# Per-batch 64x64 products as four array tiles side by side, in place of a block-diagonal weight

## What was changed

Each batch gets a product of its own with 64 rows, 64 stationary columns (64 features of x) and 64 moving columns (the matrix). Its rows (partitions 0 to 63 or 64 to 127) and the partitions of its output place it on one of four 64x64 tiles of the array. The two batches of a pair write two different banks, so two `t` share two banks: bank `MIX_FIRST + j` holds the batches of parity j. The banks become two large tensors, so that one access of ScalarE or VectorE reads a `t` out of two banks. The conversions go in the order t = 0, 2, 1, 3, and from the third on `y_hi` waits for the `y_lo` that reads the same two banks. `mix_done` is raised by 2 after each second `t`. The waits of the steady mix (inputs, and now the whole of the last hidden tile) move in front of the last of the four down products of tile 8. The zero fill of `mixw` and its semaphore go.

```diff
-    MIX_BANKS = (2, 3, 0, 1)
+    W = TOK // 2
+    MIX_FIRST = (2, 0)
+    Y_ORDER = (0, 2, 1, 3)
...
-        mixw = sb("mixw", [P, PAIRS, P], F32)
+        mixw = sb("mixw", [P, PAIRS, C], F32)
...
+        banks = ctx.enter_context(nc.psum_tensor("banks", [P, 4, TOK], F32))
+        bank = [banks[:, n, :] for n in range(4)]
+        accs = ctx.enter_context(nc.psum_tensor("accs", [P, KD, TOK], F32))
+        acc = [accs[:, m, :] for m in range(KD)]
...
-            eng.dma_start(mixw[half, j // 2, half],
+            eng.dma_start(mixw[half, j // 2, :],
...
+        def y_psum(psum, t):
+            first = MIX_FIRST[t // 2]
+            return psum[:, first:first + 2, (t % 2) * W:(t % 2 + 1) * W].rearrange("p b (q d) -> p q b d", d=C)
+
+        def by_batch(y):
+            return y.rearrange("p (q b d) -> p q b d", b=2, d=C)
...
-            def mix_product(psum, t, pair):
-
-                return pe.matmul(psum[t][:, pair * P:(pair + 1) * P], xr[:, pair, t * P:(t + 1) * P],
-                                 mixw[:, pair, :], start=True, stop=True)
+            def mix_products(psum, t, pair):
+
+                for j in range(2):
+                    rows, to = slice(j * C, (j + 1) * C), (t % 2) * W + pair * C
+                    for at in (0, C):
+                        mm = pe.matmul(psum[at:at + C, MIX_FIRST[t // 2] + j, to:to + C],
+                                       xr[rows, pair, t * P + at:t * P + at + C], mixw[rows, pair, :],
+                                       start=True, stop=True)
+                return mm
...
-            def mix(c):
-
+            def mix_ready(c):
                 pe.wait_ge(xr_in, c * 16)
                 for pair in range(PAIRS):
                     pe.wait_ge(mixw_in[pair], (c + 1) * 2 * 16)
+                pe.wait_ge(silu_done, c * TILES)
+                pe.wait_ge(hid_done, c * TILES)
+
+            def mix():
+
                 for t in range(KD):
-                    if t == 0:
-                        pe.wait_ge(hid_done, c * TILES - 1)
-                    if t == 2:
-                        pe.wait_ge(silu_done, c * TILES)
-                    if t == 3:
-                        pe.wait_ge(hid_done, c * TILES)
                     for pair in range(PAIRS):
-                        mm = mix_product(mix_psum, t, pair)
-                    mm.then_inc(mix_done, 1)
+                        mm = mix_products(banks, t, pair)
+                    if t % 2:
+                        mm.then_inc(mix_done, 2)
...
                 for m in range(KD):
+                    if mix_behind and m == KD - 1:
+                        mix_ready(c + 1)
...
             def y_high(c, psum):
-                for t in range(KD):
-                    act.wait_ge(mix_done, c * KD + t + 1)
-                    act.activation(y_hi[:, t, :], psum[t][:], ACT.Copy).then_inc(y_hi_done, 1)
+
+                for n, t in enumerate(Y_ORDER):
+                    act.wait_ge(mix_done, c * KD + 2 * (t // 2 + 1))
+                    if n > 1:
+                        act.wait_ge(y_lo_done, c * KD + n - 1)
+                    act.activation(by_batch(y_hi[:, t, :]), y_psum(psum, t), ACT.Copy).then_inc(y_hi_done, 1)
...
             def y_low(c, psum):
-                for t in range(KD):
-                    dve.wait_ge(y_hi_done, c * KD + t + 1)
-                    dve.tensor_tensor(y_lo[:, t, :], psum[t][:], y_hi[:, t, :].bitcast(F32),
+                for n, t in enumerate(Y_ORDER):
+                    dve.wait_ge(y_hi_done, c * KD + n + 1)
+                    dve.tensor_tensor(by_batch(y_lo[:, t, :]), y_psum(psum, t), by_batch(y_hi[:, t, :].bitcast(F32)),
                                       ALU.subtract).then_inc(y_lo_done, 1)
...
-            dve.memset(mixw[:], 0.0).then_inc(mixw_zero, 1)
```

More of the change, by code:

```diff
@@ L164, in adaln_ffn_kernel @@
         wsum = sb("wsum", [P, 4], F32)
-        bank = [ctx.enter_context(nc.psum_tensor(f"bank{n}", [P, TOK], F32)) for n in range(4)]
-        acc = [ctx.enter_context(nc.psum_tensor(f"acc{m}", [P, TOK], F32)) for m in range(KD)]
-        mix_psum = [bank[b] for b in MIX_BANKS]
+        banks = ctx.enter_context(nc.psum_tensor("banks", [P, 4, TOK], F32))
+        bank = [banks[:, n, :] for n in range(4)]
+        accs = ctx.enter_context(nc.psum_tensor("accs", [P, KD, TOK], F32))
+        acc = [accs[:, m, :] for m in range(KD)]
         small_in = sem("small_in")
@@ L208, in adaln_ffn_kernel @@
         w_hi_done = sem("w_hi_done")
-        mixw_zero = sem("mixw_zero")
         mask_step = sem("mask_step")
@@ L368, in _ @@
             sp.wait_ge(mix_idx_in, 16)
-            sp.wait_ge(mixw_zero, 1)
             for pair in range(PAIRS):
@@ L436, in first_mix @@
                     for t in range(KD):
-                        mm = mix_product(acc, t, pair)
-                        if pair == PAIRS - 1:
-                            mm.then_inc(mix_done, 1)
-            def mix(c):
+                        mm = mix_products(accs, t, pair)
+                        if pair == PAIRS - 1 and t % 2:
+                            mm.then_inc(mix_done, 2)
+            def mix_ready(c):
                 pe.wait_ge(xr_in, c * 16)
@@ L484, in first_gate_up @@
                 for ready, ys, done in ((y_hi_done, ys_hi, False), (y_lo_done, ys_lo, True)):
-                    for k in range(KD):
-                        pe.wait_ge(ready, k + 1)
+                    for n, k in enumerate(Y_ORDER):
+                        pe.wait_ge(ready, n + 1)
                         for which, finished in ((0, gate_done), (1, up_done)):
@@ L489, in first_gate_up @@
                                            ys[k] if exact else ys[k].bitcast(F32),
-                                           start=(k == 0 and not done), stop=(k == KD - 1 and done))
-                            if k == KD - 1 and done:
+                                           start=(n == 0 and not done), stop=(n == KD - 1 and done))
+                            if n == KD - 1 and done:
                                 mm.then_inc(finished, 1)
@@ L496, in up, with down @@
                                True, True).then_inc(up_done, 1)
-            def down(c, i, exact):
+            def down(c, i, exact, mix_behind=False):
                 pe.wait_ge(hid_lo_done, c * TILES + i + 1)
                 for m in range(KD):
+                    if mix_behind and m == KD - 1:
+                        mix_ready(c + 1)
                     mm = split_products(acc[m][:], [weight(i, 2, m)], [hid_hi[:, i % (LAG + 1), :]],
@@ L617, in chunk @@
                             down(c, i - LAG - 1, exact)
-                        down(c, i - LAG, exact)
+                        down(c, i - LAG, exact, i == TILES - 1 and not last)
                 if not last:
-                    mix(c + 1)
+                    mix()
                     for i in range(TILES - LAG, TILES):
@@ L658, in tiles @@
                         if i >= LAG:
-                            down(0, i - LAG, exact)
+                            down(0, i - LAG, exact, i == TILES - 1)
                     if i1 == TILES - 1:
-                        mix(1)
+                        mix()
                         for i in range(TILES - LAG, TILES):
@@ L820, in chunk @@
                 if not last:
-                    y_high(c + 1, mix_psum)
+                    y_high(c + 1, banks)
             act.dma_start(tile_stage[0], ffn0_w[:, 0]).then_inc(tile_in[0], 16)
@@ L826, in _ @@
             act.wait_ge(mix_idx_in, 16)
-            act.wait_ge(mixw_zero, 1)
             for j in ACT_MIX:
@@ L830, in _ @@
             keep_tile(0)
-            y_high(0, acc)
+            y_high(0, accs)
             keep_tile(1)
@@ L847, in _ @@
                         act.activation(w_hi[:, k, :], w_stage[:, k, :], ACT.Copy).then_inc(w_hi_done, 1)
-            y_high(1, mix_psum)
+            y_high(1, banks)
             with act.Fori(1, CHUNKS - 1) as c:
@@ L1030, in chunk @@
                 if not last:
-                    y_low(c + 1, mix_psum)
+                    y_low(c + 1, banks)
             def make_mask():
@@ L1063, in make_mask @@
                 dve.wait_ge(const_done, 4)
-            dve.memset(mixw[:], 0.0).then_inc(mixw_zero, 1)
             test_tile(0)
-            y_low(0, acc)
+            y_low(0, accs)
             test_tile(1)
@@ L1106, in _ @@
                     dve.tensor_scalar(qw[:], q_stage[:], -ROUND, None, ALU.add).then_inc(qw_done, 1)
-            y_low(1, mix_psum)
+            y_low(1, banks)
             make_mask()
```

## What the kernel has to compute

```python
def _L0_cond_ref(x, conditions, weights):      # x (64, 64, 512), weights (200, 64, 64)
    w = weights[conditions]
    return jnp.einsum('bct,bcd->bdt', x, w)

def _L0_ffn_ref(x, gate_w, up_w, down_w, gate_s, up_s, down_s):   # ternary weights, 512 -> 1408 -> 512
    g = jnp.einsum('th,ih->ti', xf, gate_w) * gate_s
    u = jnp.einsum('th,ih->ti', xf, up_w) * up_s
    return jnp.einsum('ti,hi->th', jax.nn.silu(g) * u, down_w) * down_s

x = x + _L0_ffn_ref(_L0_cond_ref(x, itok_B_1_198, L0_cond_weights), ...)
x = x + _L1_ffn_ref(_L1_cond_ref(x, ...), ...)   # a layer with adapters, then one with quantised tokens
```

## Where the time went without the edit

| | before |
|---|---|
| time, median of 3 | 676.76 us |
| the profiled execution's own time | 677.02 us |
| its span | 675.2 us |
| TensorE matmul busy | 663.3 us (98%), 3212 matmuls |
| VectorE, ScalarE busy | 372.9 us (55%), 206.8 us (31%) |
| chain that ended last | TensorE 96%, of it 4% line L428 (the mix) |
| mean granted TensorE clock | 0.999 |

### Profiler output for the unedited kernel

The page is one execution under the profiler, slowest core; times in us unless marked ns, Lnnn a source line. Parts: engine busy times, 40 slices in busy tenths (PEclk is TensorE's granted clock), DMA queues, the critical chain, the costliest instruction groups (busy, mean ns, idle before and its releaser), DMA issues.

```text
span 675.2 us, 9680 instructions
## 1 busy us (share of the span) xinstructions
PE 663.3 (98%) x3212; PEld 544.1 (81%) x3212; DVE 372.9 (55%) x484; ACT 206.8 (31%) x319; POOL 21.1 (3%) x35
## 2 busy tenths in 40 slices
PE   7999999999999999999999999999999999999996
PEld 4888888788887888878888788887888788887885
DVE  4887736826277261863628535375543845257366
ACT  4663332124221242213422124221332124322251
POOL 2100001000010000100001000000001000010000
PEclk9999999999999999999999999999999999999999
DMA  7785433422034120450105401153101430024202
GB/s 259 239 302 166 75 83 48 93 79 72 0 58 112 48 70 0 70 145 3 70 6 76 136 23 47 16 77 124 65 5 29 64 124 1 0 44 82 94 3 62
DMA packets 94412, 51.82 MB, mean 77 GB/s; under 512 B 75282, under 2 KB 78370, under 8 KB 94130
## 3 DMA queue, kind: packets, MB, share of 16 engines
q1 hardware_dynamic: 93826, 50.55, 29.1%
q10 hardware_dynamic: 464, 0.85, 0.4%
q0 software_dynamic: 96, 0.05, 0.1%
HBM read 41.73 MB, written 9.70 MB: 76 GB/s over the span
## 4 chain that ended last, share of the span: by engine, by line
PE 96%; DVE 1%; SPq 1%; issue 1%; DMA 0%; ACT 0%; POOL 0%; DVEq 0%
PE bank L462 47%; PE acc L462 24%; PE bank L511 4%; PE bank L512 4%; PE bank L513 4%; PE bank L428 4%; PE bank L551 4%; PE bank L523 2%; PE bank L543 1%; PE bank L542 1%; PE bank L691 1%; PE acc L691 0%; DVE y_lo L883 0%; SPq L285 0%; DMA mixw<-mix_w 0%
## 5 line engine op out<-in xcount | busy, mean ns | idle before, releaser
L462 PE MATMUL bank<-y_hi,ffn 128*128 128x512 f32 x696 | 272.5, 392 | 2.1 <-POOL flags L1159 1.3
L462 PE MATMUL bank<-y_lo,ffn 128*128 128x512 f32 x696 | 271.0, 389 | 0.0
L462 PEld LDWEIGHTS bank<-y_hi,ffn 128*128 128x128 f32 x696 | 130.7, 188 | 30.8 <-issue 3.4
L462 PEld LDWEIGHTS bank<-y_lo,ffn 128*128 128x128 f32 x696 | 130.7, 188 | 26.9
L462 PE MATMUL acc<-hid_hi,ffn 128*128 128x512 f32 x352 | 137.6, 391 | 0.0
L462 PE MATMUL acc<-hid_lo,ffn 128*128 128x512 f32 x352 | 137.0, 389 | 0.0
L892 DVE SCALAR_TENSOR_TENSOR hid<-bank,vecs,gated 128x512 f32<-128x512 f32 x88 | 65.1, 740 | 93.6 <-PE bank L462 93.6
L790 ACT ACTIVATE hid_hi<-hid 128x512 fp32r<-128x512 f32 x88 | 55.6, 632 | 182.9 <-DVE hid L892 161.9
L781 ACT ACTIVATE gated<-bank,vecs 128x512 f32<-128x512 f32 x88 | 60.5, 687 | 133.0 <-PE bank L462 133.0
L898 DVE TENSOR_TENSOR hid_lo<-hid,hid_hi 128x512 fp32r<-128x512 f32 x88 | 60.9, 692 | 66.8 <-ACT hid_hi L790 66.8
L462 PEld LDWEIGHTS acc<-hid_hi,ffn 128*128 128x128 f32 x352 | 66.1, 188 | 13.5
(11 more groups left out here) (139 smaller groups left out, 542.8 us busy)
## 6 DMA issues: line engine op xcount, KB each, us to landing
xc<-x_cols SPq DMA_DIRECT2D x32, 256.0 KB, 3.7
b_own<-b_split SPq DMA_DIRECT2D x128, 64.0 KB, 2.2
out<-xc SPq DMA_DIRECT2D x32, 256.0 KB, 2.1
xr<-x_rows SPq DMA_DIRECT2D x7, 1024.0 KB, 5.1
a_own<-a_split SPq DMA_DIRECT2D x64, 64.0 KB, 2.4
xc<-ffn_w SPq DMA_DIRECT2D x4, 768.0 KB, 5.1
w_stage<-ffn_w SPq DMA_DIRECT2D x3, 768.0 KB, 5.6
h<-ffn_w SPq DMA_DIRECT2D x3, 768.0 KB, 6.0
```

Source lines behind the costliest of these rows:

```text
L462: mm = pe.matmul(psum, lhs[k][exact], part if exact else part.bitcast(F32), start=first and k == 0 and part is hi[k], stop=last and k == n ...
```

## On the chip

The kernel now needs 1.1% less time.

The changed kernel takes 669.50 us (median of 4, 668.75 to 669.88) against 676.63 us (median of 4): ratio 0.9893, 95% interval 0.9876 to 0.991. It is 1.1% faster, where +0.3% was forecast, with 666 to 684 as the range.

A forecast was written before the change was run, and what follows sets the result against it. TensorE was taken as the limit, 98% busy. Each of eight mixes (first layer's products) was to cost 0.2 us more, +1.6 us, and the start +0.3 us, giving 678.5 us, range 666 to 684.

The forecast's parts named there:

- What bounds it, and what stays hidden: Whole kernel: TensorE is the limit, 98% busy; the conversions, about 3.5 us a chunk, stay hidden behind its work.
- the moved wait for the last hidden tile: In front of the mix (first layer's products): with tile-shape switching and starts, some 0.2 us more a chunk.
- how many tiles run side by side: In the mix: one product's two records can't overlap, only neighbours on different tiles can, so 64 x 54 = 3.5 us.
- the other side: In the mix: four tiles do run side by side, 1.7 to 2 us, about 664 us; faster 0.37.
- The pace of one tile: In the mix: a record is two passes over its moving columns, about 54 ns for 64 columns.
- a longer chain of conversions: At the kernel's start: the chain on two banks delays DVE's test of the second weight tile, estimated +0.3 us.
- The change of tile shape: At the mix: switching tile shape, with starts and the wait on the last hidden tile, costs some 0.2 us a chunk.

## Looking back

### Why the prediction was wrong

**What bounds it, and what stays hidden: right.** TensorE was 98% busy before and after, and what its line took less came off the end. The conversions of the mix's results (`y_hi` and `y_lo`) stayed hidden with 0.88 us to spare, and the moved wait for the last hidden tile cost nothing.

**The step that failed: how many tiles run side by side.** The profile records each fp32 product as two matmuls. The prediction said that these two records must stand behind each other on their tile, so that only neighbours in the order can overlap and a mix costs about one record time a product, 64 x 54 ns = 3.5 us. The mix took 2.03 us, against 3.49 before: seven later mixes gained 9.7 us, of which 7.6 were left in the span. That four tiles run side by side is the main cause of the 1.1%. It was shown by changing nothing but the order of the same 128 records: on one tile at a time the mix took 6.35 us (kernel 698.6 us), on two tiles by turns 3.36 us (678 us, for two tiles of the same rows as for two of the same output partitions), on four 2.03 us (669.5 us). With four tiles a record costs 15.8 ns, against 109 in the kernel before, which needed a quarter as many. The prediction named this as the other side, with 1.7 to 2 us a mix and 664 us, at a chance of 0.37 for any kind of faster. The measured time lies between that and the forecast, nearer to the rejected side. 664 us was not reached because the mix took 2.03 us, just over the upper end of that estimate, because the first of the eight mixes goes at the pace of its inputs and gains nothing, and because of what was given back at the start and at the loop's entry.

The Trainium skill states the rule I went against: "Tiles operate independently" (TensorEngine Tiling (Array Packing), Key Properties), with weight loads and matmuls of different tiles in parallel. These runs agree. They don't agree with the same skill's remark in TensorE: Matmul & The Clock Gate, The mechanism, that a weight load overlaps running matmuls only where the rows differ: two tiles of the same rows took 3.36 us, as did two of different rows.

**The pace of one tile: right in size, wrong in cause.** The prediction read 109 ns for 128 columns as two passes over the moving columns, hence 54 ns for 64; one tile's records came 58 ns apart. That 54 ns came near is luck: the change halves the columns on both sides at once. The moving columns don't set the pace. With 128 stationary and 64 moving columns on two tiles, half as many records took 3.72 us, 112 ns a record on its tile, the same as with 128 moving columns before, and the kernel took 681.45 us, slower than before; with 64 stationary and 32 moving columns the mix took 2.00 us. A record costs about 0.9 ns for each of its stationary columns. That the loading is what takes it is likely, since the weight-load records are 53 ns shorter with 64 columns than with 128, but was not shown apart. So splitting the block-diagonal product by its rows alone gains nothing; the gain needs the stationary side split too, to 64 columns, so that a tile's record takes 58 ns in place of 112. Splitting both ways makes four times the records, each half as long, four at a time: half the time.

The Trainium skill, TensorE: Matmul & The Clock Gate, LDWEIGHTS (loading the stationary operand), gives "ldweights_ns ≈ P / 1.2" for P columns; worked out from that, an estimate, it is 107 ns for 128 and 53 ns for 64. The runs agree, with some 5 ns more.

**Terms of the rest.** The first gate product of the kernel was forecast 0.3 us later, for a longer chain of conversions, and came 0.73 us later. The conversions, of which the third and fourth now wait for a `y_lo`, account for 0.26 us of it, about the forecast. The granted clock accounts for 0.24 us and had no term: it fell to 0.50 at 11.22, after TensorE had waited 0.96 and 1.34 us for inputs. The last 0.23 us is that the last inputs came later in that execution (TensorE could start on the last pair of batches of the first chunk at 11.24 against 11.01; in four other runs with the same first mix it did so at 10.85 to 11.09). The waits alone don't explain the fall of the clock: with 64x128 tiles TensorE waited only 0.27, 0.33 and 0.39 us for the same inputs and the clock fell at 10.20, and in the kernel before it waited 0.87, 0.24 and 0.53 us and the clock stayed at 1.00. Idle products in the waits kept the clock at 1.00 but did not shorten the kernel (669.75 us), since they delayed the last pair to 11.89; the 0.24 us comes from the starts alone (6.93 us from the last pair to the gate product with the clock at 0.50, 6.69 and 6.67 in two runs in which the last pair ran at 1.00). The gap of TensorE at the entry into the chunk loop grew from 0.28 to 1.16 us, which no term of the prediction had. With as many instructions it was 0.39 us with the mix slowed to 6.35 us by its order alone, 0.49 and 0.69 with mixes of 3.36 us, and 0.88 to 1.23 with mixes of 2.0 us. So at one number of instructions it grows as the mix gets quicker. The number may count as well: with half as many records in 3.72 us it was 0.29. What is waited for there stays open.

The sum of rows: 7 x 1.38 us gained at the later mixes, less 0.73 and 0.88 us given back at the start and the loop entry, and less about 0.4 us in small pieces, makes the 7.6 us of the span.

### What to carry to other kernels

When a product wastes part of the array on zeros, split it until both its rows and its stationary columns fit a tile, and order the stream so that neighbours use different tiles; the same products in another order took three times as long here. Before judging what a small fp32 product costs, find out which side sets its pace: change the stationary and the moving columns apart. Where a stage that keeps TensorE busy gets shorter in front of waits for inputs, look at the granted clock behind it.

### What the runs showed of the hardware that was not expected

- A small fp32 record's time goes by its stationary columns: 112 ns with 128 of them and 64 or 128 moving, 58 ns with 64 and 64, and the mix hardly changed (2.03 to 2.00 us) with 32 moving.
- Two 64x64 tiles on the same rows overlap as well as two on the same output partitions: 3.36 us a mix for both, 2.03 us for all four.
- Where the order changes from one tile to the next only after 16 records, the mix took 6.35 us, less than the 7.1 us that an overlap of neighbours alone would leave: three pairs of records start 4 to 6 ns apart at each change, so records behind the change seem to start ahead of some that stand before it.
- The change of tile shape costs little: in front of the mix, from the last full product's start to the first mix record, 0.32 us, where it was 0.23 without a change of shape.
